# A token shift in 128 pieces, and TensorE's iterations written out straight

**Trace summary.** One profiled execution on the slowest core, in us unless ns is written; L12 is line 12 of the kernel. 1 busy time (PEld: TensorE's weight loads), 2 busy tenths in 40 slices (PEclk: granted clock), 3 DMA queues, 4 the chain that ended last, 5 costly groups with the idle time before them and its releaser, 6 DMA issues.

```text
span 2218.9 us, 57710 instructions
## 1 busy us (share of the span) xinstructions
PE 1891.3 (85%) x21376; PEld 1446.2 (65%) x21376; DVE 1740.4 (78%) x3113; ACT 1650.5 (74%) x3063; POOL 1075.3 (48%) x653
## 2 busy tenths in 40 slices
PE   5889876989798898789887988987898988889983
PEld 3455434767676776677666777766776776777762
DVE  6688649988788888778887888887787788888853
ACT  4667646888787787778877887877787778778860
POOL 3533215654554545645555554555454555455530
PEclk7899978999899999999999999999999998999996
DMA  2000001111211111111112111021111121110110
GB/s 73 2 3 1 26 25 41 35 45 29 62 33 47 48 31 61 33 48 41 38 37 63 33 47 48 25 67 32 45 44 37 37 59 38 40 55 21 42 35 24
DMA packets 59091, 86.04 MB, mean 39 GB/s; under 512 B 30456, under 2 KB 37944, under 8 KB 58808
## 3 DMA queue, kind: packets, MB, share of 16 engines
q1 hardware_dynamic: 58808, 81.89, 12.6%
HBM read 20.08 MB, written 2.10 MB: 10 GB/s over the span
## 4 chain that ended last, share of the span: by engine, by line
PE 46%; issue 15%; DVE 11%; ACT 6%; SPq 2%; DMA 1%; DVEq 0%; ACTq 0%; POOL 0%; POOLq 0%
PE ffn_ps L1630 7%; PE score_ps L1616 6%; PE turn_ps L1599 5%; PE proj_ps L1559 5%; PE turn_ps L1574 5%; PE proj_ps L1560 4%; PE proj_ps L1561 4%; PE ffn_ps L1657 3%; PE turn_ps L1583 3%; PE ffn_ps L1663 3%; DVE ready L889 2%; DVE turned L874 2%; SPq L388 1%; DVE probs L899 1%; PE score_ps L1610 1%
## 5 line engine op out<-in xcount | busy, mean ns | idle before, releaser
L563 POOL TENSOR_TENSOR unit<-unit,table 128x1024 f32<-128x1024 f32 x192 | 507.2, 2662 | 474.1 <-ACT squares L1173 345.4
L568 POOL TENSOR_TENSOR probs<-probs,rrow 128x512 f32<-128x512 f32 x192 | 365.2, 1902 | 225.9 <-DVE rrow L910 225.8
L1574 PE MATMUL turn_ps<-ident,ready 128*128 128x128 f32 x1536 | 235.4, 279 | 155.4 <-ACT q_diag L1207 73.3
L1574 PEld LDWEIGHTS turn_ps<-ident,ready 128*128 128x128 f32 x1536 | 183.8, 143 | 223.3 <-issue 157.7
L1559 PE MATMUL proj_ps<-wqkv_hi,shift_lo 128*128 128x512 f32 x576 | 312.4, 542 | 17.8 <-ACT unit L1166 11.9
L889 DVE TENSOR_TENSOR ready<-turned,rnorm 128x1024 f32<-128x1024 f32 x192 | 243.8, 1280 | 90.8 <-PE turn_ps L1574 86.3
L1166 ACT ACTIVATE unit<-proj_ps 128x512 f32<-128x512 f32 x384 | 230.3, 600 | 26.1 <-PE proj_ps L1561 15.6
L1222 ACT ACTIVATE probsT<-turn_ps 64x512 f32<-64x512 f32 x384 | 227.3, 592 | 17.4 <-PE turn_ps L1583 13.2
L1560 PE MATMUL proj_ps<-wqkv_lo,shift_hi 128*128 128x512 f32 x576 | 236.1, 410 | 0.0
L880 DVE TENSOR_TENSOR turned<-turned,unit 128x1024 f32<-128x1024 f32 x192 | 233.4, 1216 | 2.1 <-POOL unit L563 2.1
L1561 PE MATMUL proj_ps<-wqkv_hi,shift_hi 128*128 128x512 f32 x576 | 234.3, 407 | 0.0
(11 more groups left out here) (149 smaller groups left out, 4059.4 us busy)
## 6 DMA issues: line engine op xcount, KB each, us to landing
v_odd<-v_even SPq DMA_DIRECT2D x96, 384.0 KB, 3.5
v_odd<-v_even SPq DMA_DIRECT2D x72, 128.0 KB, 3.4
xcur<-XB SPq DMA_DIRECT2D x23, 256.0 KB, 3.6
gelu<-in_wqkv SPq DMA_DIRECT2D x14, 256.0 KB, 3.4
wo_s<-in_wo SPq DMA_DIRECT2D x6, 512.0 KB, 3.4
gelu<-in_wqkv SPq DMA_DIRECT2D x6, 512.0 KB, 3.7
f_shift<-xmid SPq DMA_DIRECT2D x24, 128.0 KB
f_shift<-xmid SPq DMA_DIRECT2D x24, 127.0 KB
```

Source lines behind the costliest of these rows:

```text
L563: pool.tensor_tensor(qk_rows(s, j), qk_rows(s, j), heads(row, H), ALU.mult).then_inc(own_out, 1)
L568: pool.tensor_tensor(probs[:, j], probs[:, j], each(rrow[:, j], 2 * WIN), ALU.mult).then_inc(probs_out, 1)
L1574: ins = pe.transpose(turn_ps[:, j, m * P:(m + 1) * P], ready[:, c, pair, :].rearrange("p h d -> p (h d)"), ident[:])
```

**Old kernel.**

| what | before |
|---|---|
| time, median of 3 runs | 2213.83 us (2212.83 to 2215.93) |
| the profiled execution: its own time / its span | 2220.71 us / 2218.9 us |
| TensorE matmul busy | 1891.3 us, 85% |
| VectorE busy | 1740.4 us, 78% |
| ScalarE busy | 1650.5 us, 74% |
| GpSimd busy | 1075.3 us, 48% |
| TensorE's granted clock, mean | 0.938 |
| chain of waits: TensorE / "issue" / VectorE / ScalarE | 46% / 15% / 11% / 6% |
| the move of v, 128 KB, from issue to landing | 3.4 us, median of 72 |

**Reference program.**

```python
def shift_tokens(t):
    a, s = jnp.split(t, 2, -1)
    s = jnp.pad(s, ((0, 0), (1, 0), (0, 0)))[:, :-1]
    return jnp.concatenate([a, s], -1)

for i in range(DEPTH):                      # DEPTH = 6
    x = attn_layer(shift_tokens(x), Wqkv[i], q_scale[i], k_scale[i], Wo[i]) + x
    x = ffn_layer(shift_tokens(x), ln_g[i], ln_b[i], W1[i], b1[i], W2[i], b2[i]) + x
```

**Change tried.** The residual's two feature halves lie apart in one buffer `mid` of four slots, with tokens inside a slot. Slots 0 and 1 are the halves of `xmid`. The first half is no longer copied; the second goes from slot 1 to slot 2, one partition on, in pieces that are contiguous within a partition: 112 and 15 of 1 KB and one of 768 bytes. The statistics and the normalisation read slots 0 and 2. The buffers of the first attention layer that lay in `xmid` and `f_shift` move into `mid`. For TensorE, Python writes the 22 inner iterations out, so its program has no loop there; the loops of the other engines stay.

```diff
@@ -157,9 +157,9 @@
         rrow = sb("rrow", [P, 2, 8])
         probsT = sb("probsT", [P, 2, 4, 2, P])
         oT = sb("oT", [P, PAIRS, SEQ])
-        xmid = sb("xmid", [P, NT, D])
+        mid = sb("mid", [P, 4, NT, D // 2])
+        xmid = mid[:, 0:2].rearrange("p h t d -> p t h d")
         stage_rows = sb("stage_rows", [P, NT, D])
-        f_shift = sb("f_shift", [P, NT, D])
         f_normT = sb("f_normT", [P, SEQ])
         gelu = sb("gelu", [P, FC, SEQ])
 
@@ -189,8 +189,8 @@
         a_rest = lies_in(kT, 2 * NT * D, 2, 2 * OPERAND * A_DH)
         a_maxT = lies_in(kT, 2 * NT * D + 4 * OPERAND * A_DH, SEQ, dt=BF16)
         a_parts = lies_in(kT, 2 * NT * D + 4 * OPERAND * A_DH + SEQ // 2, 2, 2, OPERAND * ROWS, dt=BF16)
-        a_yT = lies_in(f_shift, 0, SEQ)
-        a_proj = xmid
+        a_yT = lies_in(mid, NT * D, SEQ)
+        a_proj = lies_in(mid, 0, NT, D)
         wqkv_a_s = lies_in(xcur, 0, 3 * D)
         wproj_a_s = lies_in(xcur, 3 * D, D)
         bqkv_a_s = lies_in(f_normT, 0, 3 * D)
@@ -382,10 +382,10 @@
             def shift_rows(f):
 
                 sp.wait_ge(xmid_out, f + 1)
-                half = D // 2
-                sp.dma_start(f_shift[:, :, 0:half], xmid[:, :, 0:half]).then_inc(f_shift_in, 16)
-                sp.dma_start(f_shift[1:P, :, half:], xmid[0:P - 1, :, half:]).then_inc(f_shift_in, 16)
-                sp.dma_start(f_shift[0:1, 1:, half:], xmid[P - 1:P, 0:NT - 1, half:]).then_inc(f_shift_in, 16)
+                whole = P - 16
+                sp.dma_start(mid[1:whole + 1, 2], mid[0:whole, 1]).then_inc(f_shift_in, 16)
+                sp.dma_start(mid[whole + 1:P, 2], mid[whole:P - 1, 1]).then_inc(f_shift_in, 16)
+                sp.dma_start(mid[0:1, 2, 1:], mid[P - 1:P, 1, 0:NT - 1]).then_inc(f_shift_in, 16)
 
             def copy_rows(it, first, second):
 
@@ -909,15 +909,19 @@
                 dve.wait_ge(sum_out, 2 * g + j + 1)
                 dve.reciprocal(rrow[:, j], rowsum[:, j]).then_inc(recip_out, 1)
 
+            def shifted(t):
+                return mid[:, 0:3:2, t, :]
+
             def residual(f):
 
                 dve.wait_ge(wo_ps, f + 1)
-                dve.tensor_tensor(xmid[:], ffn_ps[:, 0, :].rearrange("p (t d) -> p t d", t=NT), XB[:, bass.ds((f & 3) * NT, NT), :], ALU.add).then_inc(xmid_out, 1)
+                dve.tensor_tensor(xmid, ffn_ps[:, 0, :].rearrange("p (t h d) -> p t h d", t=NT, h=2),
+                                  XB[:, bass.ds((f & 3) * NT, NT), :].rearrange("p t (h d) -> p t h d", h=2), ALU.add).then_inc(xmid_out, 1)
 
             def ffn_stats(f):
 
                 dve.wait_ge(f_shift_in, 16 * 3 * (f + 1))
-                norm_stats(lambda t: f_shift[:, t, :], f, f_stats, f_meanvar, f_eps)
+                norm_stats(shifted, f, f_stats, f_meanvar, f_eps)
 
             def ffn_product(f, c):
 
@@ -928,11 +932,11 @@
 
             def ffn_store(f):
                 dve.wait_ge(w2_ps, f + 1)
-                dve.tensor_tensor(XB[:, bass.ds((f & 3) * NT, NT), :], ffn_ps[:, 0, :].rearrange("p (t d) -> p t d", t=NT),
-                                  xmid[:], ALU.add).then_inc(ffn_stored, 1)
+                dve.tensor_tensor(XB[:, bass.ds((f & 3) * NT, NT), :].rearrange("p t (h d) -> p t h d", h=2),
+                                  ffn_ps[:, 0, :].rearrange("p (t h d) -> p t h d", t=NT, h=2), xmid, ALU.add).then_inc(ffn_stored, 1)
 
             def ffn_normed(f):
-                norm_rows(lambda t: f_shift[:, t, :], lambda t: f_norm[:, t, :], f, f_rstd, f_normed)
+                norm_rows(shifted, lambda t: f_norm[:, t, :].rearrange("p (h d) -> p h d", h=2), f, f_rstd, f_normed)
 
             def sequence(it, first=False, last=False):
 
@@ -996,7 +1000,7 @@
 
             dve.memset(v_odd[0:WIN, 0, :], 0.0).then_inc(setup_b, 1)
             dve.memset(kT[:, :, 0:WIN], 0.0).then_inc(setup_b, 1)
-            dve.memset(f_shift[0:1, 0, D // 2:], 0.0).then_inc(setup_b, 1)
+            dve.memset(mid[0:1, 2, 0, :], 0.0).then_inc(setup_b, 1)
             root_residue(0, 0)
             for j in range(2):
                 rotated(0, 0, j)
@@ -1752,7 +1756,7 @@
             project(0, 2, 1, 0)
             turn_rows(0, 1, 0)
             sequence(0, first=True)
-            with pe.Fori(1, LAST) as it:
+            for it in range(1, LAST):
                 sequence(it)
             sequence(LAST, last=True)
             g = DEPTH * BATCH * NT - 1
```

**Forecast.** TensorE was taken as the fullest engine, busy 66.1 of 74.9 us per iteration, its idle time limiting the gain. The shift's 84 us and the branch's 33 us made 117 us: about 2097 us, range 2050 to 2150.

**Outcome.** Faster: a run takes 9.7% less time than it did.

The changed kernel takes 2001.15 us (median of 4 runs, 1997.82 to 2001.98) where the kernel before took 2214.57: a ratio of 0.9034, with a 95% interval of 0.9018 to 0.9050, 213 us less. That is faster than the forecast's range of 2050 to 2150 us. In this kernel the lines from TensorE's on are four further down: L1574 of before is L1578 here, L1599 is L1603, L1638 is L1642.

The account below looks back on a forecast made before the run.

Parts of the forecast that it names:

- both savings: Shift, 84 us, and TensorE's loop branch, 33 us: said to draw on the same idle time of TensorE, 117 us together.
- how much of VectorE's wait reaches the end: Ahead of the statistics: nearly all of VectorE's 5.85 us wait goes, 3.5 us counted, 24 times: 84 us.
- the cap: Around the statistics, TensorE can use at most its idle time: 0.8 us before and 4.2 us after they begin.
- The branch: At TensorE's turn end: straight code removes a 2.33 us stop 22 times, at most 51 us; 1.5 us counted, 33 us.
- The opposite end that the forecast feared: TensorE's straight code fetched late: two more 2.33 us stalls a turn, 103 us, some 2233 us; slower given chance 0.03.
- The reason given for the shift: In SyncE's queue: copies in 256-byte pieces hold the third issue 6.47 us; 128 pieces should remove nearly all VectorE's wait.

**Why the prediction was wrong: both savings came out whole, and TensorE's idle time was no cap.**

**The main cause.** The kernel became 213 us faster because VectorE no longer waits for the shifted rows (some 144 to 159 us) and TensorE no longer stops at the end of its loop (56 to 71 us). The new shift alone brought 2216.4 us to 2057.5, the straight code alone 2216.4 us to 2145.4; together they give 15 us less than the two savings added, and why they share that much is not shown. The wait went because the moved half is sent over 112 and 15 partitions: the same 1 KB pieces in one transfer over 127 partitions left VectorE waiting 99.6 us, and the kernel took 2098.9 us.

**The step that failed: how much of VectorE's wait reaches the end.** The forecast found VectorE idle 5.85 us a turn ahead of the statistics, let TensorE use at most its own idle time around that, 5 us, and counted 3.5 us, 84 us in all. The runs gave 6.0 to 6.6 us a turn: each microsecond of that wait costs about one. All these kernels have TensorE written out straight and differ in how the half is moved (the kernel before took 2213 to 2217 us beside each of them):

| how the second half is moved | VectorE's wait in all, us | time, us | over the fastest, us |
|---|---|---|---|
| 112 + 15 partitions, 1 KB pieces (the change) | 3.3 | 2001.2 | 0 |
| 112 + 15 partitions, 256-byte pieces | 3.8 | 2003.1 | 1.9 |
| 112 + 15 partitions, 128-byte pieces, 5 issues | 20.5 | 2026.8 | 25.6 |
| 127 partitions, 1 KB pieces | 99.6 | 2098.9 | 97.7 |
| as before: 127 partitions, 256-byte pieces | 144.3 | 2145.4 | 144.3 |
| 127 partitions, 128-byte pieces (a single run) | 179.2 | 2178.9 | 177.8 |

The trace of before pointed to it. Its chain of waits (start, us, what) runs through the whole of the idle time, from VectorE's last work to the statistics, as here in 18 of the 24 turns:

```profile
1058.73 0.07 DVE rnorm L864
1058.80 6.04 issue
1064.84 0.08 DVE stats L627
```

Here a wait that the chain held from end to end was worth about its length. In five other turns the chain runs through the third of the shift's copies, which SyncE's queue held for some 6.5 us behind the first two, and on to the next layer's weights, whose load stands behind it in that queue:

```profile
592.40 6.46 SPq L388
```

```profile
600.16 3.65 DMA gelu<-in_wqkv
```

ScalarE waited for these weights 47.8 us in all before the change and 17.1 after it. The forecast had no term for this second cost of the held queue. VectorE waits in these turns too, so it is inside the savings above.

**Why the cap failed: TensorE's busy time fell too.** The forecast took that time as fixed. The same matmuls between the first and the last residual sum were busy 54.8 us less after the change, while TensorE's idle time fell by 156.3 us. This is no third saving: the two add up to the 211.1 us that this stretch became shorter, more than the 207.9 us that TensorE had been idle in it. In the kernel before TensorE sat idle for 2.42 us until VectorE had normalised the rows, and soon after ran the same matmuls of weights times v at half the clock. The timeline of that start, then two stretches of matmuls, before and after the change:

```profile
1068.94 1.10 PE L1638 MATMUL ffn_ps<-ident,xcur 128*128 128x128 f32 x4 [2.42 <-DVE xcur L648]
```

```profile
1070.40:1073.20 2.80, 2.80 (x58) 2.80 (x54) 2.80 (x4) 1.08 (x2) 2.12 (x1) 0.50 0.25 63
```

```profile
989.55:991.50 1.95, 1.95 (x65) 1.94 (x64) 1.95 (x3) 1.71 (x4) 1.95 (x2) 1.00 0.04 8
```

Granted clock 0.50 is the 1.2 GHz level, 1.00 the 2.4 GHz level: 58 such matmuls took 2.80 us before, and 65 took 1.95 after. With the straight code alone a stretch of 2.80 us at 0.50 is there as before, and the whole run's mean granted clock was 0.94, as in the kernel before. With the new shift alone it was 0.96, as after the whole change. So the clock came back with the shift, and TensorE's idle time was no cap on what the shift could give.

**The branch.** This term was too small as well. The forecast read a stop of 2.33 us from one turn's end and counted 1.5 us of it, 33 us in 22 turns, because both savings were to draw on the same idle time. Written out straight without the new shift, TensorE saves 71 us, or 3.2 us a turn; with it 56 us, or 2.6. The stop came out whole and a little more. The profile's page points to the fetching of instructions: their queue moved 223 packets and 3.65 MB with the loop, 168 and 2.75 MB without, so a turn of the loop fetched 2.5 packets of some 16 KB that straight code does not. The Trainium skill's page "Runtime: NRT & Kernel Launch", section "Instruction fetch mechanics", says that a taken branch out of the instructions at hand forces a fetch before work goes on; the stop of 2.32 us at the loop's end and the 55 packets agree. That the loop made the stop is shown, as it goes with the loop alone; that the fetch fills it was not timed. The opposite end that the forecast feared, straight code fetched late, is not seen: the kernel became faster, and there is less to fetch.

**The reason given for the shift.** The forecast saw rightly that the third of the shift's copies was held in SyncE's queue and that VectorE's wait would go (145.7 to 3.3 us), but laid it to pieces of 256 bytes and their number. So the wait went as forecast for another reason, and that is luck. In the changed kernel 511 pieces of 256 bytes took 2003.1 us, and 1019 pieces of 128 bytes 2178.9 us in transfers over 127 partitions but 2026.8 us when each was split over 112 and 15. Even 127 pieces of 1 KB took 2098.9 us in one transfer over 127 partitions. The split is what counts. The 127 packets of 1 KB took 6.3 us in one transfer, never more than two at once and at a share of 0.07 of the 16 DMA engines, about one engine. Split over 112 and 15 partitions they took 1.1 us, and the larger part ran at a share of 0.73. The Trainium skill's page "DMA: Bandwidth & Descriptors", section "Why a DMA increments its semaphore by 16 and not by 1", says how the number of engines is chosen for a transfer issued from SyncE: the largest number up to 16 that divides the slowest dimension on both sides, so 127 partitions run on one. The shares of 0.07 and 0.73 agree with it.

**What to carry to other kernels.**

Look at how many partitions a transfer spans before its bytes and pieces: a shift by one partition is naturally 127 of them, and cutting it into 112 and 15 was worth 98 us here at the same piece size. If the chain of waits holds an idle stretch from end to end, do not cut its worth down to the idle time of the fullest engine: here it came out whole, 144 us for a wait of 144 us, and the clock that rose with it is part of that sum and no addition to it. Look too at what stands in the queue behind a held issue; here it was the next layer's weights. A loop on the fullest engine is worth writing out if its trace shows a stop at each turn's end and the instruction queue moves more than the straight program would.

**What was not expected of the hardware.**

- Pieces of 1 KB did not save the transfer over 127 partitions: 127 of them left VectorE waiting 99.6 us in all, 508 of 256 bytes (with the unmoved half copied as well) 144.3.
- Half the bytes over 127 partitions did not help: two transfers of 508 pieces of 128 bytes held the next issue 4.4 to 5.2 us each, and VectorE waited 179.2 us.
- Straight code fetched less than the loop, 2.75 MB against 3.65 MB, although the program is longer.
